# Edge counts per tile pair built once in the first stage and kept as bytes, in place of building them in each later stage

## The diff under test

The count tables are built in the first stage, for 75 of the 85 groups. Windows are now cut finer: two tiles share a window of 20 nodes, the fifth tile has one of 12, so a group's table is 125 x (25 x 52), made from five pairs of one-hots of 128 and 500 (or 300) columns. ScalarE copies each table from PSUM into SBUF as bytes, where all 75 stay. The gathers of the first stage remain as they were. In the later stages a unit of five groups is five pieces: ScalarE widens four of them to bf16 and VectorE one, TensorE applies each piece in five matmuls of 260 columns, and VectorE adds 15 narrow windows to the accumulator, each with an address of its own loaded from SBUF. The last ten groups are gathered in one batch of 50 indirect DMAs. The self-interaction moves from the end of the first stage to its beginning, the split of the node table into parts from GpSimd to VectorE, and the first stage's window matmul trails by a group.

```diff
+QS = (((0, 1), 0, 20), ((2, 3), 20, 20), ((4,), 40, 12))
+NQ = len(QS)
+CW = sum(w for _, _, w in QS)
+MOST_W, LEAST_W = max(w for _, _, w in QS), min(w for _, _, w in QS)
+COUNTS = BLOCKS * MOST_W
...
-COUNT_CUTS = [0, 9 * WINDOW, 17 * WINDOW, COUNTS]
+UNITS = 15
+KEPT = UNITS * UNIT
+PIECES = 5
+PIECE = BLOCKS // PIECES
+BANKS = 3
+BEFORE = 12
+BATCH = GROUPS - KEPT
+BATCH_TILES = BATCH * GROUP
+BATCHES = -(-GROUPS // BATCH)
...
+        adjacency = sb("adjacency", [128, KEPT, BLOCKS * CW], U8)
...
+        def over_units(eng, unit, middle, before=BEFORE):
+            for u in range(BANKS):
+                unit(u, u, False)
+            with eng.Fori(1, BEFORE // BANKS) as r:
+                for c in range(BANKS):
+                    unit(eng.snap(r * BANKS + c), c, True)
+            for u in range(BEFORE, UNITS):
+                if u == before:
+                    middle()
+                unit(u, u % BANKS, True)
...
+                def gather_batch(v, nb, ph=ph):
+                    pool.wait_ge(batch_src_ready[ph - 1], nb)
+                    pool.wait_ge(batch_free[ph - 1], nb)
+                    pool.wait_ge(table_in[ph], 16)
+                    pool.nop(nofuse=True)
+                    for t in range(BATCH_TILES):
+                        pool.indirect_dma_start(
+                            out=batch_rows[:, t // GROUP, t % GROUP, :], out_offset=None, in_=tables[ph],
+                            in_offset=bass.IndirectOffsetOnAxis(ap=batch_src[:, t:t + 1], axis=0),
+                        ).then_inc(batch_in[ph - 1][t // (2 * GROUP)], 16)
...
+            def keep_counts(group, q):
+                i, n, s, use, r, lap, a, kept, _, third, full = group
+                tiles, off, w = QS[q]
+                act.wait_ge(counted, a * NQ + (q + 1))
+                nc.scalar.copy(adjacency[:, bass.ds(i, 1), :].rearrange("p g (b w) -> p (g b) w", w=CW)[:, :, off:off + w],
+                               counts_ps[:, 0:BLOCKS * w].rearrange("p (b w) -> p b w", w=w)
+                               ).then_inc(counts_kept, 1)
...
+                def widen(u, c, again, ph=ph):
+                    for k, p in enumerate(ACT_PIECES):
+                        if again or c:
+                            act.wait_ge(applied[ph - 1], u * PIECES + (p + 1 - PIECES))
+                        nc.scalar.copy(piece[p][:, :, :], adjacency[:, bass.ds(u * UNIT, UNIT), p * PIECE * CW:
+                                                                    (p + 1) * PIECE * CW]
+                                       ).then_inc(act_pieces[ph - 1], 1)
...
+            for b in range(BLOCKS):
+                last = nc.tensor.matmul(psum[:TILE, SI_BANKS[b // 16], (b % 16) * FEAT:(b % 16 + 1) * FEAT],
+                                        of_block(h_t, b), si[:, :], start=True, stop=True)
...
+                def count(group, q):
+                    i, n, s, use, r, lap, a, kept, second, third, full = group
+                    tiles, off, w = QS[q]
+                    pe.wait_ge(edges_hot, a * NQ + (q + 1))
+                    if q or second:
+                        pe.wait_ge(counts_kept, a * NQ + q)
+                    for t in tiles:
+                        last = nc.tensor.matmul(counts_ps[:, 0:BLOCKS * w], row_hot[s][:, t, :],
+                                                column_hot[s][:, t, 0:BLOCKS * w], start=(t == tiles[0]),
+                                                stop=(t == tiles[-1]))
+                    last.then_inc(counted, 1)
...
                     def ahead(group):
+                        counting = group(-1) is not None and group(-1).kept
+                        if counting:
+                            count(group(-1), 0)
                         if group(2) is not None:
                             hidden(group(2))
+                        if counting:
+                            count(group(-1), 1)
                         if group(1) is not None:
                             weights(group(1))
-                        window(group(0))
+                        if counting:
+                            count(group(-1), 2)
+                        if group(-1) is not None:
+                            window(group(-1))
...
+                    def apply(u, c, again, ph=ph):
+                        if again:
+                            pe.wait_ge(sums_added[ph - 1], u * ADDS - (BANKS - 1) * ADDS)
+                        for p in range(PIECES):
+                            if p == 2:
+                                pe.wait_ge(dve_pieces[ph - 1], u + 1)
+                            else:
+                                pe.wait_ge(act_pieces[ph - 1], u * (PIECES - 1) + (p + 1 if p < 2 else p))
+                            for b in range(PIECE):
+                                last = nc.tensor.matmul(applied_ps[c], parts[:, p * PIECE + b, :],
+                                                        piece[p][0:TILE, :, b * CW:(b + 1) * CW],
+                                                        start=(p == 0 and b == 0),
+                                                        stop=(p == PIECES - 1 and b == PIECE - 1))
+                            last.then_inc(applied[ph - 1], 1)
+                    def sum_batch(v, nb, ph=ph):
+                        pe.wait_ge(batch_hot_ready[ph - 1], nb)
+                        for g in range(BATCH):
+                            if g % 2 == 0:
+                                pe.wait_ge(batch_in[ph - 1][g // 2], nb * (2 * GROUP * 16))
+                            if g % UNIT == 0:
+                                pe.wait_ge(batch_added[ph - 1], nb * HALVES)
+                            for tiles, off, w in QS:
+                                for t in tiles:
+                                    last = nc.tensor.matmul(batch_ps[g // UNIT][:, g % UNIT, off:off + w],
+                                                            batch_rows[0:TILE, g, t, :], batch_hot[:, g, t, 0:w],
+                                                            start=(t == tiles[0]), stop=(t == tiles[-1]))
+                            if g % UNIT == UNIT - 1:
+                                last.then_inc(batch_summed[ph - 1], 1)
+                        pe.wait_ge(batch_summed[ph - 1], nb * HALVES + 1)
...
+            def edge_hots(group, q):
+                i, n, s, use, r, lap, a, kept, _, third, full = group
+                if not kept:
+                    return
+                tiles, off, w = QS[q]
+                if q == 0 and third:
+                    dve.wait_ge(counted, a * NQ - NQ)
+                for t in tiles:
+                    vec.tensor_scalar(row_hot[s][:, t, :], columns[:TILE, 0:128],
+                                      src_p[:, bass.ds(i * GROUP + t, 1)], None, ALU.is_equal)
+                    last = vec.tensor_scalar(column_hot[s][:, t, 0:BLOCKS * w], columns[:TILE, 0:BLOCKS * w],
+                                             key_of[:, bass.ds(i * GROUP + t, 1)], None, ALU.is_equal)
+                last.then_inc(edges_hot, 1)
...
                 if group(-1) is not None:
                     times_sh1(group(-1))
                 products(group(0))
+                edge_hots(group(0), 0)
+                sum_products(group(0))
+                edge_hots(group(0), 1)
                 if group(1) is not None:
                     factor_d(group(1))
-                sum_products(group(0))
+                edge_hots(group(0), 2)
...
+                    top, mid, lowest = (parts[:, :, k * FEAT:(k + 1) * FEAT] for k in range(PARTS))
+                    vec.memset(parts[:, :, ROWS:128], 0.0)
+                    dve.wait_ge(h_ready[1] if ph == 1 else y_ready, 1)
+                    done(vec.tensor_copy(top, h[:, :, :]))
+                    done(vec.tensor_tensor(xc[:, :, :], h[:, :, :], top, ALU.subtract))
+                    done(vec.tensor_copy(mid, xc[:, :, :]))
+                    vec.tensor_tensor(lowest, xc[:, :, :], mid, ALU.subtract).then_inc(parts_ready[ph - 1], 1)
+                    def widen(u, again, ph=ph):
+                        if again:
+                            dve.wait_ge(applied[ph - 1], u * PIECES + (3 - PIECES))
+                        vec.tensor_copy(piece[2][:, :, :], adjacency[:, bass.ds(u * UNIT, UNIT), 2 * PIECE * CW:
+                                                                      3 * PIECE * CW]).then_inc(dve_pieces[ph - 1], 1)
+                    def add_windows(windows, rows, row, g0, sem_of, before, after=None, ph=ph):
+                        for g in range(UNIT):
+                            _, at = nc.values_load_multi_w_load_instructions(
+                                row[0:1, bass.ds((g0 + g) * NQ, NQ)], engines=(mybir.EngineType.DVE,), min_val=0,
+                                max_val=NODES)
+                            for q, (tiles, off, w) in enumerate(QS):
+                                m = g * NQ + q
+                                if after is not None and m == 0:
```

(191 more changed lines are left out.)

638 lines of the change are left out of this document (244 added, 394 removed).

## What the kernel has to compute

```python
h = relu(layernorm(x))
# first layer: weights of each edge from a small network, message from h[src]
w = (relu(edge_feat @ W1 + b1) @ W2 + b2).reshape(e, 4, 8, 8)
m0, m1 = messages(h[src], edge_sh, w)          # 8 and 8x3 numbers an edge
x = x + concat(segment_sum(m0, dst), segment_sum(m1, dst)) + self_interaction(h)
h = relu(layernorm(x))
# two mean aggregations over the same edges
def sage(z, W_l, b, W_r):
    return segment_sum(z[src], dst) / max(degree, 1) @ W_l + b + z @ W_r
x = x + sage(relu(sage(h, W1_l, b1, W1_r)), W2_l, b2, W2_r)
```

## Baseline

| What | Before |
|---|---|
| time, median of 3 runs | 1184.68 us (1173.9 to 1184.79) |
| the profiled execution's own time, and its span | 1175.89 us, 1174.0 us |
| busy: TensorE, VectorE, ScalarE, GpSimd | 883.6, 847.2, 540.7, 828.7 us |
| first stage, its steady stretch | 40 to 565 us |
| between the first and the second stage | 565 to 622 us |
| second stage (85 groups in 17 units) | 622 to 862 us |
| dense layers between second and third stage | 862 to 909 us |
| third stage | 909 to 1160 us |
| one-hot pairs built in the later stages (125 x 125 and 125 x 1200, bf16) | 510 |
| ScalarE's copy of 768 PSUM elements a partition to f16 | 0.80 us |
| VectorE idle on "issue" ahead of a stage's last adds, 9 address loads each time | 4.6 us in 2 times |

### Its profile

One profiled execution on the slowest core, in us unless ns is written; L12 is line 12 of the kernel. 1 busy time (PEld: TensorE's weight loads), 2 busy tenths in 40 slices (PEclk: granted clock), 3 DMA queues, 4 the chain that ended last, 5 costly groups with the idle time before them and its releaser, 6 DMA issues.

```text
span 1174.0 us, 27575 instructions
## 1 busy us (share of the span) xinstructions
PE 883.6 (75%) x7271; PEld 580.3 (49%) x7271; DVE 847.2 (72%) x2085; ACT 540.7 (46%) x1814; POOL 828.7 (71%) x799
## 2 busy tenths in 40 slices
PE   2568777777768777777967788887785878778885
PEld 1345445555545455544845455554553545445554
DVE  5588888888888888888698576776538756666662
ACT  3355555455555455555234444554432344444442
POOL 3677777777777777777246877777825778887873
PEclk9687877777777777778568898998887989989896
DMA  2111111111111111111020000000000000000000
GB/s 99 29 28 27 24 27 27 24 27 27 24 27 27 24 27 27 25 26 24 5 59 12 10 12 11 11 11 11 11 5 20 10 11 11 11 11 11 11 11 21
DMA packets 35603, 25.04 MB, mean 21 GB/s; under 512 B 16330, under 2 KB 34517, under 8 KB 35480
## 3 DMA queue, kind: packets, MB, share of 16 engines
q0 software_dynamic: 24480, 12.58, 7.8%
q1 hardware_dynamic: 9724, 10.31, 3.8%
q10 hardware_dynamic: 1372, 1.82, 0.5%
HBM read 23.03 MB, written 1.61 MB: 21 GB/s over the span
## 4 chain that ended last, share of the span: by engine, by line
POOL 30%; issue 23%; PE 21%; DMA 12%; DVE 7%; ACT 3%; DVEq 1%; POOLq 1%; ACTq 0%; SPq 0%
POOL gath L426 19%; POOL pool_rows L457 11%; DMA pool_rows<-table,pool_src 9%; PE psum L786 7%; PE psum L810 3%; DMA gath<-table,src_slot 3%; PE psum L723 3%; DVE column_hot L1107 2%; PE psum L694 2%; PE psum L797 2%; PE psum L710 1%; ACT distance L535 1%; PE psum L842 1%; PE psum L747 1%; DVE row_hot L1105 1%
## 5 line engine op out<-in xcount | busy, mean ns | idle before, releaser
L426 POOL DMA_INDIRECT gath<-table,src_slot x425 | 403.7, 950 | 150.4 <-issue 124.0
L457 POOL DMA_INDIRECT pool_rows<-table,pool_src x340 | 402.5, 1184 | 119.0 <-issue 95.4
L786 PE MATMUL psum<-column_hot,row_hot 125*128 125x432 bf16 x1530 | 316.1, 363 | 17.7 <-DVE column_hot L1107 11.3
L1107 DVE TENSOR_SCALAR column_hot<-columns,key 125x1200 bf16<-125x1200 int16 x510 | 268.1, 526 | 0.0
L1105 DVE TENSOR_SCALAR row_hot<-columns,src_p 125x125 bf16<-125x125 int16 x510 | 135.3, 265 | 141.8 <-PE psum L786 140.7
L786 PEld LDWEIGHTS psum<-column_hot,row_hot 125*128 125x128 bf16 x1530 | 152.4, 105 | 148.2 <-issue 35.9
L723 PE MATMUL psum<-hot,msg 125*96 125x48 f32 x850 | 110.6, 287 | 125.3 <-DVE msg L999 121.6
L710 PE MATMUL psum<-w,hid 64*125 64x256 f32 x850 | 200.1, 497 | 0.0
L535 ACT ACTIVATE distance<-const,dst_rel 125x48 f32<-125x48 f32 x765 | 188.1, 324 | 0.3
L988 DVE TENSOR_REDUCE msg<-prod 125x240 f32<-125x1920 f32 x85 | 182.1, 2143 | 0.1
L723 PEld LDWEIGHTS psum<-hot,msg 125*96 125x96 f32 x850 | 98.8, 199 | 165.0 <-DVE msg L999 164.9
(11 more groups left out here) (117 smaller groups left out, 720.3 us busy)
## 6 DMA issues: line engine op xcount, KB each, us to landing
gath<-table,src_slot POOLq DMA_INDIRECT x425
pool_rows<-table,pool_src POOLq DMA_INDIRECT x340, 2.4
ef<-in_ef_t_dram SPq DMA_DIRECT2D x85, 46.9 KB
ef<-in_ef_t_dram SPq DMA_DIRECT2D x85, 31.2 KB
table<-h ACTq DMA_DIRECT2D x3, 390.6 KB
inv_deg<-inv_row SPq DMA_DIRECT2D x1, 1171.9 KB, 6.9
sh_all<-in_sh_dram SPq DMA_DIRECT2D x1, 830.1 KB
x<-in_x_dram SPq DMA_DIRECT2D x1, 390.6 KB
```

The costliest lines, as they stand in the source:

```text
L426: pool.indirect_dma_start(out=gath[r][:, t, :], out_offset=None, in_=tables[0], in_offset=bass.IndirectOffsetOnAxis(ap=src_slot[r][:, t:t ...
L457: pool.indirect_dma_start(out=pool_rows[s][:, t, :], out_offset=None, in_=tables[ph], in_offset=bass.IndirectOffsetOnAxis(ap=pool_src[s][: ...
L786: last = nc.tensor.matmul(counts_ps[c][:, i, 0:z - a], row_hot[:, e, :], column_hot[:, e, a:z], start=(t == 0), stop=(t == GROUP - 1))
L1107: vec.tensor_scalar(column_hot[:, e, :], columns[:TILE, :], key[:, bass.ds(tile, 1)], None, ALU.is_equal).then_inc(edges_hot[ph - 1], 1)
```

## Expected

VectorE was to bound the first stage at 7.5 us a group and later units at about 7.5 us; 1184 + 100 - 25 - 241 gave about 1018 us, predicted as 1020 us, within 945 to 1110.

## On the chip

Change in run time: +4.0%.

The kernel became slower: 1228.42 us in the median of 4 runs (1227.42 to 1229.46) against 1182.53 us in 4 runs of the kernel before (1173.9 to 1184.79), a ratio of 1.040 (95% interval 1.035 to 1.046). The prediction was 1020 us, within 945 to 1110.

A forecast was written before the change was run, and what follows sets the result against it.

The forecast's parts named there:

- its pace: First stage: five pairs of one-hots add about 2.0 us, so VectorE exceeds the gathers; 7.5 us a group with waits.
- what came back at its edges: Self-interaction leaves the first stage's tail and the split into parts leaves GpSimd: about 25 us back.
- 100 us more in the first stage: First stage: 75 groups of 7.5 us and 10 of 6.2 are 625 us, 100 more than before.
- the step that failed: Later stages: fifteen units at about 7.5 us, bound by VectorE, plus gathered batch: 125 us a stage, 241 us less for both.
- dependent adds of 0.22 us: Later stages, VectorE: 15 dependent adds a unit, about 0.22 us each by the table.
- address loads of 0.25 us: Later stages, VectorE: 15 address loads a unit, about 0.25 us each by the table.
- The rest of a unit: Later stages, a unit: 25 TensorE matmuls about 3 us, four ScalarE widenings about 5 us, one VectorE widening.
- The way to the other side: Gathers and VectorE slow each other to 9 us a group, adds hold later stages: about 1240 us; slower given 0.06.
- The second half: Part of the slower case: the adds hold the later stages at 180 us each.

## Looking back

### Why the prediction was wrong

The main cause: in the later stages VectorE's instruction queue loads three window addresses for every group and makes registers of them, one group after another, with only VectorE's one widening a unit to hide behind. A group took 2.37 to 2.55 us, of which the adds themselves were 0.78. With the address loads taken out and the adds sent to fixed places, the kernel took 924.49 us in place of 1228.42, and the later stages 79 and 81 us in place of 227 and 239.

- **The first stage: its pace was right, what came back at its edges was not.** It was said that five pairs of one-hots would make VectorE the limit at 7.5 us a group. From one z_d (a product that VectorE sums once a group) to the next the trace after has 7.75 and 7.55 us, as here:

```profile
400.65 0.29 DVE L1048 TENSOR_REDUCE z_d<-dprod 125x40 f32<-125x120 f32 x1
...
408.40 0.28 DVE L1048 TENSOR_REDUCE z_d<-dprod 125x40 f32<-125x120 f32 x1
...
415.95 0.28 DVE L1048 TENSOR_REDUCE z_d<-dprod 125x40 f32<-125x120 f32 x1
```

 With the one-hots left out for 73 groups a group fell to 6.22 us, and the second stage began 108 us earlier. The forecast was 100 us more in the first stage and 25 us back around it, 75 us together. From the first z_d to the last the stage took 101 us longer (630 us against 529), but the second stage began 95 us later, so only about 6 us came back. The end became 18 us shorter, but the first z_d came 11 us later, at 52.6 us in place of 41.2: VectorE waited there for the self-interaction at its new place. The sum had no term for that.

```profile
38.14 11.84 PE L762 MATMUL psum<-si,h_t 32*125 32x32 f32 x50 [13.93 <-DMA bias_rows<-bias_parts]
...
50.09 1.05 DVE L1009 TENSOR_TENSOR x<-x,psum 125x512 f32<-125x512 f32 x2 [17.48 <-PE psum L762]
```

- **The later stages: the step that failed.** The forecast was 125 us a stage, 241 us less in all; the stages took 227 and 239 us, 25 us less. It named the right engine and the right two pieces, dependent adds of 0.22 us and address loads of 0.25 us, but summed them to about 1.4 us a group where 2.45 was measured. The adds were near: 0.26 us. The loads were mis-sized: 0.25 us an address was forecast, and about 0.6 us was measured. The 0.25 us came from the idle time that the trace before shows ahead of the last adds of its two later stages, 4.6 us for twice nine addresses. But that was only the part of the load that earlier work left uncovered. For the third stage before, these are the rows of VectorE's queue (duration in ns, then first and last start) and of VectorE:

```profile
L1074 DVEq FUSED_REGOPS  x9: 183/183/190, 1141.6 to 1143.8; - x9
L1074 DVEq SEQ_ASSERT  x9: 23/23/23, 1141.8 to 1144.0; - x9
L1074 DVEq TENSOR_LOAD <-base_row x1: 859/859/859, 1140.7 to 1140.7; - x1
```

```profile
1141.43 0.51 DVE L1107 TENSOR_SCALAR column_hot<-columns,key 125x1200 bf16<-125x1200 int16 x1
1144.40 0.20 DVE L1085 TENSOR_TENSOR acc<-acc,psum 96x48 f32 x1 [2.46 <-issue]
```

 The nine addresses took 3.3 us, 0.37 us each, and for the first 1.2 us of that VectorE was still at one-hots. Nine are also the cheap case, as one load of nine (0.86 us) takes hardly more than one of three (0.745 us). The price of smaller loads was to be had from the queue's rows over the whole run before:

```profile
L1074 DVEq FUSED_REGOPS  x170: 183/183/198, 611.8 to 1143.8; - x170
L1074 DVEq SEQ_ASSERT  x170: 23/23/33, 612.0 to 1144.0; - x170
L1074 DVEq TENSOR_LOAD <-base_row x34: 310/1183/1206, 611.4 to 1140.7; - x34
```

 Most loads of five addresses took 1.18 us (six of thirty took 0.60), and each address then 0.28 us from one register step to the next: 0.52 us an address, before the add's own step. With 0.22 us for an add that gives an estimate of 2.2 us for a group of three, near the 2.45 measured. The kernel before paid for 85 addresses a stage, largely under work that was longer; the change raised them to 255 and took that work away. With one address a group in place of three the kernel took 1023.64 us. The address loads alone, with the adds neither chained nor at loaded addresses, still held 1102.21 us.

- **The rest of a unit: near.** Four widenings were put at about 5 us and the matmuls at about 3, both below VectorE's part, and neither set the pace. The matmuls were busy 4.7 us a unit at a mean granted clock of 0.62, and 3.5 us without the loads, at 0.89. VectorE's widening took 1.5 us where the forecast left it about 0.45, but most of that hid a load. Without the loads ScalarE set the pace, with 1.18 us a piece, and the stages took 80 us, far below the forecast 125.

- **The way to the other side.** The prediction named gathers that stretch beside the one-hots as the strongest way to a slower kernel. They did not: a gather beside the new one-hots took 968 ns on average, against 950 before; why the later stages' gathers took 1184 ns before is open. The second half, adds that hold the later stages at 180 us each, is what happened, and more so; it got too small a chance. That the 1240 us named for this way lie near the 1228.42 measured is luck: its first stage, at 9 us a group, was too long and its later stages too short.

The Trainium skill, in Advanced Engine Details and Errata, Sequencer Loop, says that a control instruction is executed by the sequencer's own code, while other engine instructions can be read and queued meanwhile. The trace agrees for engine instructions that stand ahead of a load: the one-hots above ran on under a load begun at 1140.7 us. It does not for those behind one: with the adds at fixed places and unchained, three adds that use no loaded address still came 1.5 us after the three before them, when the load and its steps between them were done.

### What to carry to other kernels

An instruction that takes its address from memory has a price on its engine's queue that no busy time shows, here about 0.6 us: look up the rows of the queue, not the idle time that happens to be left, and multiply by the number of addresses. Cutting one wide add into several narrow ones makes matmuls and tables smaller and the addresses more; where the engine has nothing long to run meanwhile, the addresses become the pace. One load for several groups is a way out that no run here tried: nine addresses took 3.3 us at once, and three loads of three with their steps are an estimated 4.8 us by the rows of the queue. When every engine of a stage is below a third busy, ask first what the queue of the engine at the end of the chain is doing.

### What the runs showed of the hardware

- An address from SBUF to VectorE's registers: the load took 0.30 us for one, 0.745 for three, mostly 1.18 for five (0.60 in six of thirty) and 0.86 for nine, so its time does not go by the number alone; a register step of 0.19 us and a bound check for each came on top. The cheap loads of five and the loads of nine are those that begin at an entry whose number is a multiple of four; no run tested why. The Trainium skill, in DMA: Bandwidth & Descriptors, Latency and other measured facts, gives a floor of about 600 ns for a tensor_load. The 0.30 us measured here lies below it, and the measurement decides.
- An add's wait for the add before it costs something with small operations: fifteen chained adds at fixed places took 2.99 us, 0.20 each, while three unchained ones took 0.33, 0.11 each. Both kernels signal a semaphore after each add, so the 0.09 us are the price of the wait for it.
- TensorE's granted clock was 0.62 while it waited for the adds and 0.89 in the same stage once the loads were gone: a low clock beside a mostly idle TensorE was here a consequence of the wait.
